# The prologue's last steps in another order, three pieces of w3 summed in weight slots, and the first clip ahead of the delta outputs

## The chip, the cores and the metric

The kernel runs on the 8 cores of one Trainium2 chip. Each core computes one of eight sequences; they share nothing but the memory. The metric is the device time of the slowest core in microseconds. The chip has two dies, cores 0 to 3 and cores 4 to 7. "Granted clock" is the share of TensorE's full 2.4 GHz that the chip lets it have in a stretch.

## The reference

Per core x is 2048 x 2048 (sequence by channel). A layer norm feeds two branches: a selective scan with 96 channels and 16 states, and a feed-forward net with ternary weights.

```python
xn = layernorm(x)
# branch 1
u = silu(conv3(layernorm'(xn) @ in_proj_W.T) + conv_b)      # 2048 x 96
dbc = u @ x_proj_W.T                                        # 6 + 16 + 16 columns
delta = softplus(dbc[:, :6] @ dt_proj_W.T + dt_proj_b) * 0.001
s = (selective_scan(u, delta, A, B, C) + u * D) @ out_proj_W.T + layernorm'(xn)
# branch 2
weight_quant(w) = clip(round(w * scale), -1, 1) / scale,  scale = 1 / mean(|w|)
h = silu(bitlinear(xn, w1)) * bitlinear(xn, w3)             # hidden 5632
g = silu(bitlinear(h, w2))
out = x + s * g
```

No product with w1, w3 or w2 can start before the mean of |w| over that whole matrix (46 MB each in float32) is known.

## The kernel before

**Stages.** The prologue goes over 16 row tiles of x (`t` = 0 to 15): statistics and normalising on VectorE, transposes and `in_proj` on TensorE, evictions on ScalarE. Beside it w1 is read once, in pieces of 128 x 2048 float32 (1 MB), to sum |w1|. Then the main phase runs over `UNITS`. A unit is 16 accumulating products of 128 x 512 into one PSUM bank: `a` units are w1 (hidden block `hb`, 128 of 512 rows `t % 4`, 512 columns of x `t // 4`), `b` units are w3. Units 0 to 79 are `a` units of five blocks of w1; their results are gated by SiLU and stored to `a_scr`, since w3's mean isn't known yet. Its sum is taken meanwhile, piece by piece. Then come the `b` units, the scan beside them, and at the end the products with w2.

**What sets the order.** All five engines run lists written out by hand, with semaphores between them. The lists of weight pieces are made at the top of the file: `PRO[t]` (w1 pieces summed beside row tile t), `TAIL` (the last seven of the summed w1 pieces, three of them by ScalarE, `m`, four by VectorE, `v`), `D1` (block 0 of w1 in four pieces, kept in their slots, since they are both summed and scaled), and `AFTER[u]`, the pieces that stand behind unit u: sums of w3 (`m`), and pieces to be quantised (`q`). Each piece is loaded by SyncE's queue in that order into `stg`, a ring of `NSTG` = 5 slots, and a load waits for its slot's earlier piece: `s_vs` (summed by VectorE), `s_pc` (passed by ScalarE) or `s_q2` (clipped by VectorE).

A piece is quantised in two steps: ScalarE scales and rounds it to int16 (`scale_piece`), VectorE clips it to fp8 into `wq` (`clip_piece`), which holds four blocks of w1 and w3. In the prologue `wq` holds the transposed tiles `zT`, up to the last `in_proj`.

**The end of the prologue.** `ip_out(g)` moves 512 columns of the in_proj result to `xin`. The convolution (three VectorE instructions, `s_cv`) gives `ucv`, ScalarE's SiLU follows (`s_u`), TensorE's four x_proj products (`s_pj`), VectorE's `bcd_out(j)` (`s_pje`), four `delta_in(j)` on TensorE and four `delta_out(j)` on VectorE into `spt`. `onesm` products spread a row factor over the partitions, and ScalarE copies them to `sxe` (`s_sxl`). `mean_sum`, `mean_total` and `mean_scale` turn the sums of |w1| into the scale. Of the first six units (`NB` = 6 banks) the 96 products are done by quarters `q` of the contraction, since the four pieces of block 0 are clipped one after the other. Units 6 and on are done one by one. Their banks come free with VectorE's multiplication `at<-ps,at` (`s_av`), whose result goes into a ring of `NG` = 8 buffers, is gated by ScalarE and stored to `a_scr`; the buffer comes free when the store has landed.

## Time and profile before

| | |
|---|---|
| median of 3 runs | 2080.04 us (2074.97 to 2199.23) |
| the profiled execution | 2079.31 us |
| its span, slowest core (core 1) | 2077.8 us |
| spans of the eight cores | 2054.7 to 2077.8 us |
| busy: TensorE, VectorE, ScalarE, GpSimd | 95%, 70%, 48%, 23% |
| data moved | 543.27 MB, 261 GB/s in the mean |

The time of an execution is a little more than the span from the first to the last instruction. A busy share is a mean over stages with different limits; the prologue ends at about 223 us of the 2078.

### The profile page before, as it was taken

The page shows a single profiled execution, that of the slowest core. Times are in us where ns is not written, and L with a number is a line of the kernel's source. Part 1 is how long each engine was busy: PE and PEld are TensorE (multiplying, and loading weights), DVE is VectorE, ACT ScalarE, POOL GpSimd, SP SyncE. Part 2 cuts the span into 40 slices and gives each one's busy share as a digit, 9 for nine tenths or more (in the row PEclk, how much of TensorE's full clock was granted, in tenths as well). Part 3 has the DMA queues.
Part 4 walks back from the last instruction along what each step waited for, and adds up shares of the span by engine and source line. Part 5 has one row for each costly group of instructions (what it writes and reads, how often), then busy time and mean ns, then how long its engine had stood idle before and what let it go on. Part 6 is the DMA issues. An engine that isn't in the chain of part 4 may idle for free.

```text
span 2077.8 us, 28339 instructions; the slowest of 8 cores (2054.7 to 2077.8 us)
## 1 busy us (share of the span) xinstructions
PE 1970.1 (95%) x9382; PEld 957.7 (46%) x9382; DVE 1449.8 (70%) x1670; ACT 995.7 (48%) x987; POOL 468.1 (23%) x445
## 2 busy tenths in 40 slices
PE   3777899999999999999999999999999999999998
PEld 3776344444444444444444444444444444444443
DVE  6996324234898887676764666688977876788785
ACT  3886567565222224666664545552343433334341
POOL 0001001000233334242420776282011011111101
PEclk7877799999999999999999999999999999999999
DMA  9997899997799997999987898984475758857561
GB/s 295 333 337 248 255 323 308 325 313 249 249 293 280 289 290 245 278 289 306 303 286 267 278 330 281 329 277 150 148 246 178 237 200 256 291 184 250 181 222 61
DMA packets 155117, 543.27 MB, mean 261 GB/s; under 512 B 22364, under 2 KB 67420, under 8 KB 118908
## 3 DMA queue, kind: packets, MB, share of 16 engines
q1 hardware_dynamic: 57212, 371.92, 55.5%
q0 software_dynamic: 29152, 85.63, 13.5%
q10 hardware_dynamic: 68608, 83.91, 11.7%
q8 instruction: 77, 1.26, 0.3%
q14 instruction: 68, 0.56, 0.1%
HBM read 445.82 MB, written 95.55 MB: 261 GB/s over the span
## 4 chain that ended last, share of the span: by engine, by line
PE 62%; DMA 11%; DVE 10%; ACT 5%; DVEq 5%; issue 4%; SPq 1%; ACTq 1%; POOLq 0%
PE ps L873 33%; PE ps L921 25%; DMA stg<-w2B 5%; DMA at<-a_scr 3%; DVEq L1275 3%; PE ps L984 2%; DVE ps L1281 2%; DMA stg<-w1B 2%; DVE at L1326 1%; ACT stg L1408 1%; DMA h_scr<-at 1%; DVE at L1274 1%; ACT stg L1412 1%; PE ps L794 1%; DVEq L1324 1%
## 5 line engine op out<-in xcount | busy, mean ns | idle before, releaser
L873 PE MATMUL ps<-qx,wq 128*128 128x512 bf16 x5632 | 1228.0, 381 | 14.5 <-DVE at L1274 7.3
L873 PEld LDWEIGHTS ps<-qx,wq 128*128 128x128 fp8e4 x5632 | 551.9, 98 | 688.6 <-issue 47.0
L1412 ACT ACTIVATE stg<-stg,th 128x2048 int16<-128x2048 f32 x132 | 261.9, 1996 | 159.9 <-DVE ps L1283 36.0
L1527 ACT ACTIVATE at<-at,th 128x512 f32<-128x512 f32 x176 | 126.4, 718 | 295.8 <-DVE at L1262 292.6
L1408 ACT ACTIVATE stg<-stg 128x2048 f32<-128x2048 f32 x120 | 228.7, 1911 | 66.0 <-DMA stg<-w2B 30.9
L1274 DVE TENSOR_TENSOR at<-ps,at 128x512 f32<-128x512 f32 x176 | 120.8, 686 | 196.4 <-ACT at L1527 136.7
L921 PE MATMUL ps<-at,qx 128*128 128x512 fp8e4 x1056 | 235.8, 379 | 1.9 <-ACT qx L1428 1.9
L1145 DVE TENSOR_TENSOR stg<-stg,ev 128x1536 int16<-128x1536 f32 (+1 forms) x120 | 191.8, 1621 | 36.5 <-DMA stg<-h_scr 35.1
L1262 DVE TENSOR_TENSOR at<-ps,at 128x512 f32<-128x512 f32 x128 | 87.6, 687 | 183.7 <-PE ps L873 125.0
L921 PEld LDWEIGHTS ps<-at,qx 128*128 128x128 f16 x1056 | 103.3, 98 | 132.0 <-issue 11.5
L1281 DVE SCALAR_TENSOR_TENSOR ps<-at,ps 128x512 f32<-128x512 f32 x172 | 119.7, 696 | 16.2 <-issue 0.4
L1114 DVE TENSOR_SCALAR wq<-stg 128x2048 fp8e4<-128x2048 int16 x88 | 123.9, 1408 | 8.7 <-ACT stg L1412 8.7
L1283 DVE TENSOR_TENSOR ps<-ps,at 128x512 f32<-128x512 f32 x172 | 120.4, 700 | 12.8
L668 POOL DMA_DIRECT2D at<-bc_scr x32 | 19.6, 614 | 470.0 <-DVE at L1332 459.0
L1428 ACT ACTIVATE qx<-stg 128x1536 f16<-128x1536 int16 (+1 forms) x60 | 82.4, 1376 | 44.7 <-DVE stg L1145 44.7
L819 PE MATMUL ps<-ident,at 128*128 128x128 f32 x256 | 43.3, 341 | 57.5 <-ACT wq L1393 41.0
L1542 ACT ACTIVATE at<-at,A_sb 96x1024 f32<-96x1024 f32 x32 | 36.0, 1147 | 127.8 <-issue 48.3
L921 PE MATMUL ps<-qx 128*128 128x512 fp8e4 x352 | 80.3, 385 | 4.5 <-DVE at L1187 4.5
L682 POOL TENSOR_TENSOR ev<-ev,at 96x1024 f32<-96x1024 f32 x32 | 75.7, 2364 | 38.8 <-DVE at L1332 38.3
L715 POOL TENSOR_TENSOR at<-at 96x1024 f32<-96x1024 f32 x32 | 77.2, 2412 | 21.2 <-DMA at<-bc_scr 19.1
L1428 ACT ACTIVATE stg<-stg 128x1536 f16<-128x1536 int16 (+1 forms) x32 | 44.0, 1376 | 62.7 <-DVE stg L1145 61.7
L1585 ACT ACTIVATE at<-at,hsd 128x512 f32<-128x512 f32 x48 | 34.4, 716 | 80.0 <-DVE at L1187 80.0
(169 smaller groups left out, 1973.0 us busy)
## 6 DMA issues: line engine op xcount, KB each, us to landing
stg<-w2B SPq DMA_DIRECT2D x88, 1024.0 KB, 12.0
stg<-w1B SPq DMA_DIRECT2D x84, 1024.0 KB, 13.1
stg<-w3B SPq DMA_DIRECT2D x84, 1024.0 KB, 12.4
stg<-h_scr SPq DMA_DIRECT2D x60, 768.0 KB, 6.0
h_scr<-at ACTq DMA_DIRECT2D x176, 256.0 KB, 9.7
stg<-h_scr SPq DMA_DIRECT2D x60, 640.0 KB, 5.8
at<-bc_scr POOLq DMA_DIRECT2D x64, 384.0 KB, 9.7
a_scr<-at ACTq DMA_DIRECT2D x72, 256.0 KB, 15.6
```

The source lines that it names most:

```text
L873: return pe.matmul(bank(u)[:], wq_s((m, hb))[:, j:j + 128], qx[:, o:o + 512], start=(c == 0), stop=(c == NCC - 1))
L921: ins = pe.matmul(ps_t[:], lhs[:, c, :], rhs[:, c * 512:(c + 1) * 512], start=(first and c == 0), stop=(last and c == KH - 1), skip_group_ ...
L1114: v.tensor_scalar(dst, src, -1.0, 1.0, ALU.max, ALU.min, saturate=False).then_inc(s_q2, 1)
L1145: v.tensor_tensor(hsi_s(n, m).rearrange("p (k c) -> p k c", c=256), hst_s(n, m).rearrange("p (k c) -> p k c", c=256), ev[:, P * 256:(P + 1 ...
L1262: v.tensor_tensor(gs(ga), bank(u)[:], sxrow(u, t // 4), ALU.mult).then_inc(s_av, 1)
L1274: v.tensor_tensor(gs(g), bank(u)[:], gs(g), ALU.mult).then_inc(s_eb, 1)
L1281: v.scalar_tensor_tensor(mx[:], gs(g), -1.0, mx[:], ALU.mult, ALU.max)
L1283: v.tensor_tensor(mx[:], mx[:], gs(g), ALU.max).then_inc(s_hm, 1)
L1408: sc.activation(stg_s(p), stg_s(p), AF.Abs, accum_out=mcol(p)).then_inc(s_pc, 1)
L1412: sc.activation(stgi(p), stg_s(p), AF.Copy, scale=wscale(PIECES[p][1])).then_inc(s_pc, 1)
L1428: sc.activation(d[:, k * 256:(k + m) * 256], hsi_s(n, m), AF.Copy).then_inc(s_hv, 1)
L1527: sc.activation(gs(g), gs(g), AF.Silu, scale=winv("1")).then_inc(s_ea, 1)
```

## The change

Five things change.

1. The last part of the prologue is in another order on TensorE, VectorE and ScalarE. The convolution is done in two parts, columns 0 to 1535 ahead of the last `ip_out`, and the rest behind it, and the SiLU likewise. The `onesm` products are four of 512 columns, in banks 4 to 7, ahead of the x_proj products. ScalarE's three `TAIL` sums stand further ahead. `ucv` and `delta` change places in `at`.
2. `delta_in` 0 and 1 use banks 6 and 7 and stand behind `mean_total`; `delta_in` 2 and 3 stand behind the 96 products of the first six units, and their `delta_out` behind VectorE's unit 5.
3. The first clip stands directly behind `mean_scale`, and `delta_out` 0 and 1 between the clips.
4. Three w3 pieces (`XTRA`) leave the ring: they are loaded into `wq`, into the places of blocks 1 to 3, once the last `in_proj` is done, and ScalarE sums them there behind the four scalings.
5. ScalarE's two passes over `spt` move from ahead of the main loop to behind unit 6.

```diff
-_pick = {_free[(i * (len(_free) - 1)) // 43] for i in range(44)}
+_pick = {_free[(i * (len(_free) - 1)) // 40] for i in range(41)}
+XTRA = _m3[:3]
+_m3 = _m3[3:]
...
+xtra = lambda i: wqf[:, (i + 1) * 2048:(i + 2) * 2048]
...
+        sy.wait_ge(s_ip, NT)
+        for i, (_, m, b, q) in enumerate(XTRA):
+            sy.dma_start(out=xtra(i), in_=wsrc[m][b, q]).then_inc(s_xt[i], 16)
...
+        for i in range(len(XTRA)):
+            sc.wait_ge(s_xt[i], 16)
+            sc.activation(xtra(i), xtra(i), AF.Abs, accum_out=wsum(XTRA[i])).then_inc(s_pc, 1)
...
+        v.wait_ge(s_zt, 4 * NT)
+        conv(0, 3 * HB)
         ip_out(NT // 4 - 1)
...
+        conv(3 * HB, L)
...
+                if u == NB - 1:
+                    delta_out(2)
+                    delta_out(3)
...
+            if u == NB:
+                sc.wait_ge(s_pje, 8)
+                sc.activation(delta, spt, AF.Relu, scale=0.001)
+                sc.drain()
+                sc.activation(spt, spt, AF.Abs)
```

How the lists stand, first **TensorE** from the `onesm` products to the first weight products. Before (L850 `onesm`, L857 x_proj, L843 `delta_in`, L839 `mean_total`, L873 weight products):

```order
L850 MATMUL ps<-at,onesm 128x128 [waits s_zev,s_sxs]
L850 MATMUL ps<-at,onesm 128x128 [waits s_sxs] x15
L857 MATMUL ps<-at,xprojT_sb 38x512 [waits s_u,s_sxl]
L857 MATMUL ps<-at,xprojT_sb 38x512 x3
L843 MATMUL ps<-at,dtT_sb 96x512 [waits s_qev,s_pje]
L843 MATMUL ps<-at,dtT_sb 96x512 [waits s_pje]
L839 MATMUL ps<-th,onesm 128x1 [waits s_pje,s_msum]
L843 MATMUL ps<-at,dtT_sb 96x512 x2
L873 MATMUL ps<-qx,wq 128x512 [waits s_pje,s_q2]
```

And with the change (L865, L870, L856, L850 and L883 in the same roles):

```order
L865 MATMUL ps<-at,onesm 128x512 [waits s_qev,s_sxs]
...
L870 MATMUL ps<-at,xprojT_sb 38x512 [waits s_zev,s_u]
L870 MATMUL ps<-at,xprojT_sb 38x512 [waits s_u] x3
L850 MATMUL ps<-th,onesm 128x1 [waits s_pje,s_msum]
L856 MATMUL ps<-at,dtT_sb 96x512 [waits s_pje,s_sxl]
L856 MATMUL ps<-at,dtT_sb 96x512
L883 MATMUL ps<-qx,wq 128x512 [waits s_q2]
...
L856 MATMUL ps<-at,dtT_sb 96x512 [waits s_pje] x2
L883 MATMUL ps<-qx,wq 128x512 [waits s_av]
```

Two `delta_in` have moved behind the first 96 weight products, and x_proj no longer waits for `s_sxl`.

On **VectorE**, from the convolution to the clips. Before (L1224 to L1229 convolution, L1204 and L1082 sums of w1, L1209 `bcd_out`, L1063 `mean_sum`, L1214 `delta_out`, L1114 clip):

```order
L1037 TENSOR_SCALAR ev<-ps,sm 96x512 [waits s_ip]
L1224 TENSOR_SCALAR at<-ev,sm 96x2048 [waits s_cst]
...
L1209 COPY at<-ps 38x512 [waits s_pj] x4
L1082 TENSOR_REDUCE mtmp<-stg 128x1 [waits s_stg2]
L1214 TENSOR_SCALAR at<-ps,sm 96x512 [waits s_pj]
L1082 TENSOR_REDUCE mtmp<-stg 128x1 [waits s_stg3]
L1214 TENSOR_SCALAR at<-ps,sm 96x512 [waits s_pj]
L1063 TENSOR_REDUCE th<-mtmp 128x1 [waits s_pc]
...
L1214 TENSOR_SCALAR at<-ps,sm 96x512 [waits s_pj] x2
L1114 TENSOR_SCALAR wq<-stg 128x2048 [waits s_pc,s_ip] x4
```

And with the change:

```order
L1231 TENSOR_SCALAR at<-ev,sm 96x1536 [waits s_cst,s_zt]
...
L1049 TENSOR_SCALAR ev<-ps,sm 96x512 [waits s_ip]
L1231 TENSOR_SCALAR at<-ev,sm 96x512
...
L1221 COPY at<-ps 38x512 [waits s_pj]
L1094 TENSOR_REDUCE mtmp<-stg 128x1 [waits s_stg3]
L1075 TENSOR_REDUCE th<-mtmp 128x1 [waits s_pc]
L1221 COPY at<-ps 38x512 [waits s_pj]
...
L1126 TENSOR_SCALAR wq<-stg 128x2048 [waits s_pc,s_ip]
L1226 TENSOR_SCALAR at<-ps,sm 96x512 [waits s_pj]
L1126 TENSOR_SCALAR wq<-stg 128x2048 [waits s_pc,s_ip]
L1226 TENSOR_SCALAR at<-ps,sm 96x512 [waits s_pj]
```

No `delta_out` stands ahead of the sum of means or of the first clip any more.

On **ScalarE**, from the last evictions of the row tiles on. Before (L1393 `z_out`, L1401 `q_out`, L1475 copies to `sxe`, L1408 sums, L1481 SiLU of `ucv`):

```order
L1401 ACTIVATE qx<-ps 128x8x128 [waits s_qt] x2
L1475 ACTIVATE at<-ps 128x512 [waits s_sxm] x4
L1476 ACT_TABLE_LOAD
L1408 ACTIVATE stg,mtmp<-stg 128x2048 [waits s_stg1]
L1408 ACTIVATE stg,mtmp<-stg 128x2048 [waits s_stg2]
L1408 ACTIVATE stg,mtmp<-stg 128x2048 [waits s_stg3]
L1481 ACTIVATE at<-at 96x2048 [waits s_cv]
```

And with the change (L1430 sums, L1423 `q_out`, L1500 and L1507 the SiLU's two parts, L1504 copies):

```order
L1430 ACTIVATE stg,mtmp<-stg 128x2048 [waits s_stg1]
L1423 ACTIVATE qx<-ps 128x8x128 [waits s_qt] x2
L1430 ACTIVATE stg,mtmp<-stg 128x2048 [waits s_stg2]
L1498 ACT_TABLE_LOAD
L1500 ACTIVATE at<-at 96x1535 [waits s_cv]
L1430 ACTIVATE stg,mtmp<-stg 128x2048 [waits s_stg3]
L1504 ACTIVATE at<-ps 128x512 [waits s_sxm] x4
L1507 ACTIVATE at<-at 96x513 [waits s_cv]
```

The three sums, for which the loads of block 0's last pieces wait, stand ahead of the copies.

## Rows read from the trace of the kernel before

**Rows 1.** TensorE in order of time: start, us busy, instruction, idle before

```profile
189.80 4.45 PE L850 MATMUL ps<-at,onesm 128*128 128x128 f32 x32
204.09 6.88 PE L857 MATMUL ps<-at,xprojT_sb 96*38 96x512 f32 x8 [9.85 <-ACT at L1481]
210.90 2.35 PE L843 MATMUL ps<-at,dtT_sb 6*96 6x512 f32 x4
...
217.39 3.72 PE L843 MATMUL ps<-at,dtT_sb 6*96 6x512 f32 x4
223.25 77.00 PE L873 MATMUL ps<-qx,wq 128*128 128x512 bf16 x317 [2.14 <-DVE wq L1114]
...
299.66 201.53 PE L873 MATMUL ps<-qx,wq 128*128 128x512 bf16 x933
```

**Rows 2.** VectorE in order of time, same columns

```profile
174.75 6.67 DVE L1204 TENSOR_REDUCE mtmp<-stg 128x1 f32<-128x2048 f32 x3
190.08 0.75 DVE L1037 TENSOR_SCALAR ev<-ps,sm 96x512 f32<-96x512 f32 x1 [8.66 <-PE ps L794]
...
194.84 2.35 DVE L1229 SCALAR_TENSOR_TENSOR at<-ev,sm,at 96x2047 f32<-96x2047 f32 x1
...
211.08 0.68 DVE L1209 COPY at<-ps 38x512 f32<-38x512 f32 x1 [0.89 <-PE ps L857]
...
214.54 1.20 DVE L1082 TENSOR_REDUCE mtmp<-stg 128x1 f32<-128x1024 f32 x1
...
216.56 0.20 DVE L1063 TENSOR_REDUCE th<-mtmp 128x1 f32<-128x45 f32 x1 [0.17 <-issue]
...
221.89 2.35 DVE L1114 TENSOR_SCALAR wq<-stg 128x2048 fp8e4<-128x2048 int16 x2
```

**Rows 3.** ScalarE in order of time, same columns

```profile
196.25 1.91 ACT L1408 ACTIVATE stg<-stg 128x2048 f32<-128x2048 f32 x1
...
201.95 1.89 ACT L1481 ACTIVATE at<-at 96x2048 f32<-96x2048 f32 x1
...
212.40 1.06 ACT L1490 ACTIVATE wq<-stg 128x1024 f32<-128x1024 f32 x1 [5.51 <-DMA stg<-w1B]
...
218.74 7.68 ACT L1412 ACTIVATE stg<-stg,th 128x2048 int16<-128x2048 f32 x4 [5.18 <-DVE th L1077]
```

**Rows 4.** Stretches of core 1: busy us by engine, granted clock, DMA share, GB/s

```profile
104.00:108.00 4.00, 4.00 (x40) 3.98 (x39) 3.70 (x4) 4.00 (x5) 0.00 (x0) 0.81 1.02 326
188.00:200.00 12.00, 6.24 (x48) 6.03 (x46) 9.60 (x6) 7.42 (x9) 0.00 (x0) 0.73 0.05 20
216.00:220.00 4.00, 3.09 (x5) 1.44 (x6) 1.55 (x6) 1.26 (x1) 0.83 (x2) 0.50 0.98 199
228.00:260.00 32.00, 32.00 (x123) 13.27 (x122) 7.06 (x10) 19.28 (x20) 0.00 (x0) 0.81 0.84 269
260.00:270.00 10.00, 10.00 (x46) 4.43 (x44) 2.10 (x4) 7.46 (x8) 0.00 (x0) 0.95 0.93 284
360.00:380.00 20.00, 20.00 (x95) 9.03 (x93) 6.87 (x7) 10.83 (x12) 2.36 (x1) 1.00 1.01 324
```

**Rows 5.** The same of core 3 (first row) and core 7 (second)

```profile
228.00:260.00 32.00, 32.00 (x150) 14.49 (x148) 10.91 (x14) 22.12 (x24) 0.00 (x0) 1.00 0.91 281
...
260.00:270.00 10.00, 10.00 (x45) 4.38 (x44) 2.72 (x4) 7.22 (x7) 0.00 (x0) 0.93 0.89 299
```

**Rows 6.** Span and mean granted clock of a core

```profile
core 3: 2058.8 us, clock 0.982
```

**Rows 7.** VectorE's multiplication of units 39 and 55, in order of time

```profile
370.08 0.69 DVE L1262 TENSOR_TENSOR at<-ps,at 128x512 f32<-128x512 f32 x1 [2.76 <-PE ps L873]
...
437.24 0.69 DVE L1262 TENSOR_TENSOR at<-ps,at 128x512 f32<-128x512 f32 x1 [3.32 <-DMA a_scr<-at]
```

**Rows 8.** 260 to 520 us: waits (total, times, longest); 260 to 420: landing

```profile
DVE at L1262 <- DMA a_scr<-at: 58.7, 21, 6.1
...
stg<-w3B SPq DMA_DIRECT2D x26, 1024.0 KB, 14.7
```

More of the change, by code:

```diff
@@ L362, in mcol, with wsum @@
     def mcol(p):
-        kind, m, b, q = PIECES[p]
+        return wsum(PIECES[p])
+    def wsum(piece):
+        kind, m, b, q = piece
         i = MC0[m] + (b if m == "2" else 4 * b + q)
@@ L416, in build_core_program @@
     bcd_sb = at[0:2 * NST + RK, 8 * KB:16 * KB]
-    ucv = at[0:D, 32 * KB:40 * KB]
+    ucv = at[0:D, 0:8 * KB]
     at8 = at[:].bitcast(F8)
@@ L460, in build_core_program @@
     s_stg = [SEM(f"s_stg{i}") for i in range(NSTG)]
+    s_xt = [SEM(f"s_xt{i}") for i in range(len(XTRA))]
     s_gset = SEM("s_gset")
@@ L842, in delta_in @@
         def delta_in(j):
[L843 removed]
+            if j >= 2:
+                pe.wait_ge(s_pje, 4 + j - 1)
+            pe.matmul(ps[6 + j % 2][0:D, :], dtT_sb[2 * NST:2 * NST + RK, :],
                       bcd_sb[2 * NST:2 * NST + RK, j * 512:(j + 1) * 512],
                       start=True, stop=True).then_inc(s_pj, 1)
[L847 to L855 removed]
+        pe.wait_ge(s_qev, 2 * NT)
+        for j in range(4):
+            pe.wait_ge(s_sxs, 4 * j + 4)
+            if j >= 2:
+                pe.wait_ge(s_ipe, j + 1)
+            pe.matmul(ps[4 + j][:], onesm[:], sxd[:, j * 512:(j + 1) * 512],
+                      start=True, stop=True).then_inc(s_sxm, 1)
+        pe.wait_ge(s_zev, 4 * NT)
         for j in range(4):
+            pe.wait_ge(s_u, 1 + j // 2)
             pe.matmul(ps[j][0:2 * NST + RK, :], xprojT_sb[:],
                       ucv[:, j * 512:(j + 1) * 512], start=True, stop=True).then_inc(s_pj, 1)
[L859 removed]
+        pe.wait_ge(s_pje, 1)
+        mean_total(1, "1", 0)
+        pe.wait_ge(s_pje, 4)
+        pe.wait_ge(s_sxl, 4)
         for j in range(2):
[L861 removed]
             delta_in(j)
[L863 to L867 removed]
         def gemm(u, c, m, hb):
@@ L882, in _ @@
                     ins.then_inc(s_mm, 1)
+        for j in range(2, 4):
+            delta_in(j)
         def row_turn(j):
@@ L1213, in delta_out, with conv @@
             v.wait_ge(s_pj, 4 + j + 1)
-            v.tensor_single_scalar(spt[:, j * 512:(j + 1) * 512], ps[4 + j][0:D, :],
+            v.tensor_single_scalar(spt[:, j * 512:(j + 1) * 512], ps[6 + j % 2][0:D, :],
                                    dtb_c, ALU.add).then_inc(s_pje, 1)
+        def conv(a, b):
+            lo, ro = max(a, 1), max(a - 1, 0)
+            v.tensor_scalar(ucv[:, a:b], xin[:, a:b], convw_c(1), convb_c, ALU.mult, ALU.add)
+            v.drain()
+            v.scalar_tensor_tensor(ucv[:, lo:b], xin[:, lo - 1:b - 1], convw_c(0),
+                                   ucv[:, lo:b], ALU.mult, ALU.add)
+            v.drain()
+            v.scalar_tensor_tensor(ucv[:, ro:b - 1], xin[:, ro + 1:b], convw_c(2),
+                                   ucv[:, ro:b - 1], ALU.mult, ALU.add
+                                   ).then_inc(s_cv, 1)
         vs = list(VSUM)
@@ L1234, in _ @@
         dual_sum(D1[0])
-        for j in range(4):
-            bcd_out(j)
+        bcd_out(0)
+        bcd_out(1)
         dual_sum(D1[2])
+        bcd_out(2)
+        dual_sum(D1[3])
+        mean_sum("1")
+        bcd_out(3)
+        mean_scale(1, "1")
+        clip_piece(D1[0])
         delta_out(0)
-        dual_sum(D1[3])
+        clip_piece(D1[1])
         delta_out(1)
-        mean_sum("1")
-        mean_scale(1, "1")
-        delta_out(2)
-        delta_out(3)
-        for p in D1:
-            clip_piece(p)
+        clip_piece(D1[2])
+        clip_piece(D1[3])
         for u in range(NU):
@@ L1471, in _ @@
         z_out(NT - 1)
+        tm = [p for p in TAIL if PIECES[p][0] == "m"]
+        sum_piece(tm[0])
         q_out(NT - 1)
+        sum_piece(tm[1])
+        sc.preload_act_table_set("silu_and_others")
+        sc.wait_ge(s_cv, 1)
+        sc.activation(ucv[:, 0:3 * HB - 1], ucv[:, 0:3 * HB - 1], AF.Silu).then_inc(s_u, 1)
+        sum_piece(tm[2])
         for j in range(4):
             sc.wait_ge(s_sxm, j + 1)
-            sc.activation(sxe[:, j * 512:(j + 1) * 512], ps[j][:], AF.Copy).then_inc(s_sxl, 1)
-        sc.preload_act_table_set("silu_and_others")
-        for p in TAIL:
-            if PIECES[p][0] == "m":
-                sum_piece(p)
-        sc.wait_ge(s_cv, 1)
-        sc.activation(ucv, ucv, AF.Silu).then_inc(s_u, 1)
+            sc.activation(sxe[:, j * 512:(j + 1) * 512], ps[4 + j][:], AF.Copy
+                          ).then_inc(s_sxl, 1)
+        sc.wait_ge(s_cv, 2)
+        sc.activation(ucv[:, 3 * HB - 1:L], ucv[:, 3 * HB - 1:L], AF.Silu).then_inc(s_u, 1)
         sc.wait_ge(s_ip, NT)
```

43 lines of the change are left out of this document (8 added, 35 removed).

## The prediction

> **What bounds the kernel now.** I read the share of busy time first, then the time-ordered rows of each engine between 165 and 265 us, then the granted clock by core. TensorE is busy 95% of the span, and once its first weight product of the main phase has started at 223.25 us it runs on without a gap, in pieces of 77.00 and 201.53 us [rows 1]. So what brings that start forward brings the end forward, unless the supply of weights or the clock takes it back. Ahead of the start TensorE is not the bound: it waits 9.85 us for ScalarE's SiLU of `ucv`, and 2.14 us for the first clip [rows 1].
>
> The chain of waits through that stretch: in_proj ends at 189.8, when `onesm` follows [rows 1]; `ip_out` at 190.08, the convolution to 197.2 [rows 2]; ScalarE sums three pieces from 196.25 and only then does the SiLU, from 201.95 to 203.8 [rows 3]; four x_proj products from 204.09, two `delta_in` [rows 1]; the rest of the reductions of w1 on VectorE and the sum of means at 216.56 [rows 2]; four scalings on ScalarE from 218.74 [rows 3]; the clip at 221.89 [rows 2]. VectorE stands idle for 8.66 us ahead of 190.08 [rows 2], and the DMA engines are at 0.05 of their time from 188 to 200 us [rows 4], since the slots of `stg` wait for sums that stand late in ScalarE's order.
>
> **The change, part by part.**
>
> *Convolution in two parts.* It takes 6.4 us now, from the end of `ip_out` at 190.83 to 197.19 [rows 2]. Its first 1536 columns need `ip_out` 0 to 2 alone, long done: three quarters, 4.8 us, go from 181.4 (174.75 + 6.67, the end of three reductions) to 186.2, inside the idle 8.66 us, and cost nothing. Behind `ip_out` a quarter is left, 1.6 us, with some 0.4 for three more starts: 2.0. It ends at 190.85 + 2.0 = 192.85.
>
> *ScalarE's order.* The SiLU of the first 1535 columns starts at 186.2 and takes three quarters of 1.89 us [rows 3]. The sums of the pieces in slots 1 and 2 move from 196.25 [rows 3] and the 2.1 us behind it to about 179.3 and 183.3, the third to about 188. Slot 1's sum now stands ahead of the last two `q_out`; it ends at 181.3, and TensorE's turn for the first of them not before, so that costs nothing. The SiLU of the last columns ends at about 195.7, behind four copies of `sxe` that follow TensorE's `onesm` products (4.45 us from 189.80 [rows 1]; 4 products of 512 columns in place of 16 of 128 are the same columns). TensorE's x_proj for the first half no longer waits for that: it goes from 194.3. Four products took 6.88 us [rows 1] at a clock near 0.50, where four at 0.81 make 4.2: done between 198.5 and 201.2, each before VectorE wants it.
>
> *Loads of the last w1 pieces.* They wait for those sums. D1[3] was issued as the third sum ended, at 202.05, and ScalarE used it at 212.40 [rows 3]: 10.3 us. Now that sum ends at 189.9, so it is there at 200.2, and wanted at 201.5.
>
> *VectorE to the sum of means*, now the longest chain: from 192.85 `tail_sum` and `dual_sum`, 2.2 us each (6.67/3), to 197.25; two `bcd_out` of 0.68 to 198.6; `dual_sum` to 200.8; `bcd_out` to 201.5; the half `dual_sum` of 1.20 to 202.7 [rows 2]; the sum of means at 202.8. It was 216.56.
>
> *From there to TensorE.* Before, 223.25 − 216.56 = 6.69 us, since two `delta_out` stood ahead of the clip. Now 2.18 to the start of the scaling, 1.92 for the first one (7.68/4) [rows 3], 0.1, 1.22 for the clip (221.89 to 223.11) and 0.14: 5.6 us. The fourth `bcd_out` falls into the time in which VectorE waits for TensorE's total. The start is at 202.8 + 5.6 = 208.4, 14.8 us earlier. TensorE's two `delta_in` ahead of it are done by 207.8 even at the 3.72 us that two take [rows 1]. The later clips come 1.9 us apart and TensorE wants them at least 5 us apart (24 products each), so the `delta_out` between them cost nothing.
>
> *What comes back.* `delta_in` 2 and 3 stand behind the first six units, where TensorE has no idle time: all of it is on the path. Two took 2.35 us in one place and 3.72 in another [rows 1], this one at a granted clock of 0.50 [rows 4]. Their new place is at 0.81, so I take the lower end, 2.3 us; the sum moves by 1.1 us by the other. Less than nothing it can't be. Their `delta_out` (0.75 us each) and ScalarE's two passes over `spt` fall into idle time between units: VectorE waits 2.76 of each 3.45 us [rows 7]. The three extra sums on ScalarE, 6.3 us from 213.1 (four scalings behind 205.4), are over by 219.4, and the first unit's result comes at about 230: hidden. They would cost only beyond 10 us.
>
> *The clock.* From 228 to 260 us core 1 is granted 0.81, between the two levels, and from 260 to 270 it is 0.95, so the full 2.4 GHz from about 262.6 [rows 4]. Core 1 has 0.81 already at 104 us [rows 4]. Core 7 shows 0.93 in the same ten us, core 3 is at 1.00 from 228 on [rows 5] and has the shorter span, 2058.8 [rows 6]; the slowest cores are those that are held down. If that stretch ends at the same 262.6, the time won is worked off at 0.81: (14.8 − 2.3) × 0.81 = 10.1 us.
>
> **Sum.** The profiled execution took 2079.3 us, 1.5 more than its span of 2077.8. 2079.3 − 10.1 = **2069.2 us**. The median of the three runs before is 0.7 above that execution, the fastest 4.3 below it.
>
> **What is late next.** VectorE up to the sum of means, and 1.3 us behind it the landing of D1[3].
>
> **The supply of weights.** From 360 to 380 us the DMA engines are full, 1.01 of their time and 324 GB/s [rows 4], and it shows. Unit 39's result is taken on time at 370.08, unit 55's at 437.24, where 370.08 + 16 × 3.45 = 425.3 would be [rows 7]. The lag of 11.9 us comes from waits for stores of `at` to `a_scr`, 58.7 us in all [rows 8]. With six banks TensorE stalls beyond 5 × 3.45 − 0.7 = 16.6 us. If it ran 10.1 us ahead of an unchanged supply, the lag would be 22.0 and it would stall for 5.4 us. Against it: three pieces, 3.15 MB or 9.7 us at 324 GB/s, leave this stretch for the hole from 188 to 200 us, and the last w1 pieces start in it too. I take no stall.
>
> **Rivals.**
> (a) The forecast, 2069.2; with the other end of `delta_in` and 1 us on either side for the chain, 2068 to 2072. Chance 0.62.
> (b) The 0.81 stretch isn't bound to 262.6 us but ends with the work, or holds fewer cores. Then 14.8 − 2.3 = 12.5 us are won: 2066.8 or less. For it: core 3. Against it: cores 1 and 7, on different dies, are let go within the same ten us. 0.14.
> (c) The supply takes back 5.4 us: 2074.6. Speaks for it: rows 8; against: the hole. 0.08.
> (d) D1[3] lands late, because the three extra transfers share its time. At the 14.7 us of the full stretch [rows 8] it comes at 204.6, ScalarE's half sum (1.25 us) ends at 205.9, and the sum of means moves by 3.1 us, −2.5 at 0.81: 2071.7. 0.06.
> (e) The start stays where it is: ScalarE's moved sums wait for their pieces and hold up `q_out`, and TensorE with it. That needs 15 us of waiting for pieces issued at 167 to 177: 2079. 0.04.
> (f) Slower: the denser start keeps cores 1 and 7 at 0.81 beyond 262.6 us. Each us more costs 0.19; the gain is gone after 53 (at 316), and a hold to 500 us costs 45: 2114. For it: the limit came in the prologue at 104 us, under load; against it: it went with TensorE busy for 38 us. 0.04.
> The other 0.02 are for what I don't see.
>
> **Numbers.** The range takes in (a), (c) and (d), and (b) to 3 us beyond its sum for the spread of the runs before: 2064 to 2077. About 2% (42 us) is what a measurement of this kernel can tell from no change. No case gains 42 us, and (f) loses it only if held beyond 530 us: 0.01 faster, 0.97 the same, 0.02 slower.
>
> **What the profile after should show.** First weight product near 208.4 us; about 5 us of gap in TensorE behind x_proj; no DMA hole from 190 to 200; the extra sums between 213 and 220; two `delta_in` of some 1.15 us behind the first 96 products; a granted 0.81 to about 262.6 on the slow cores; unit 55's result taken less than 12 us late. A start later than 211 us, gaps of TensorE before 500 us, or another length of the 0.81 stretch would prove a step wrong.

## The result, and the profile after

| | before | after |
|---|---|---|
| median, 19 runs each, on the same chip | 2081.49 us | 2074.15 us (2059.54 to 2335.29) |
| the profiled execution, its span | 2079.31, 2077.8 us | 2072.63, 2071.1 us |
| first weight product, mean of eight cores | 221.1 us | 206.3 us |
| from the start of `onesm` to it, mean | 32.6 us | 20.5 us |

The ratio of after to before is 0.9957, 95% interval 0.9936 to 0.9978: 8.9 us less (4.6 to 13.3), a real gain, but within 2%. The ratio leaves out the disturbed executions, which the ranges of single times still contain. Forecast were 2069.2 us and a gain of 10.1 us (0.9951).

The spans of the cores come first. The slowest is core 6 now, and it is 30 us behind the fastest:

```profile
core 2: 2040.8 us, clock 0.987
...
core 6: 2071.1 us, clock 0.973
```

TensorE of core 6 in order of time (start, us busy, instruction, idle before; `th` is the sum of means), which answers to [rows 1]:

```profile
185.88 4.38 PE L865 MATMUL ps<-at,onesm 128*128 128x512 f32 x8
190.19 4.40 PE L870 MATMUL ps<-at,xprojT_sb 96*38 96x512 f32 x8
199.99 0.56 PE L850 MATMUL ps<-th,onesm 128*128 128x1 f32 x2 [5.39 <-DVE th L1075]
200.68 3.69 PE L856 MATMUL ps<-at,dtT_sb 6*96 6x512 f32 x4
205.75 27.17 PE L883 MATMUL ps<-qx,wq 128*128 128x512 bf16 x94 [1.38 <-DVE wq L1126]
232.84 2.42 PE L856 MATMUL ps<-at,dtT_sb 6*96 6x512 f32 x4
235.60 259.72 PE L883 MATMUL ps<-qx,wq 128*128 128x512 bf16 x1128 [0.33 <-issue]
```

The 9.85 us of waiting ahead of x_proj [rows 1] are gone, 5.39 us of waiting for the sum of means have come behind it. The two `delta_in` cut the weight products at 232.84, and up to w3's mean total (the product that sums w3's means, L850) at 495.34 no other gap follows.

VectorE, which answers to [rows 2], same core and columns:

```profile
172.84 6.67 DVE L1216 TENSOR_REDUCE mtmp<-stg 128x1 f32<-128x2048 f32 x3
...
182.47 1.81 DVE L1236 SCALAR_TENSOR_TENSOR at<-ev,sm,at 96x1535 f32<-96x1535 f32 x1
186.17 0.75 DVE L1049 TENSOR_SCALAR ev<-ps,sm 96x512 f32<-96x512 f32 x1 [1.89 <-PE ps L805]
...
188.45 0.75 DVE L1236 SCALAR_TENSOR_TENSOR at<-ev,sm,at 96x512 f32<-96x512 f32 x1
...
195.48 2.29 DVE L1094 TENSOR_REDUCE mtmp<-stg 128x1 f32<-128x2048 f32 x1 [0.70 <-DMA stg<-w1B]
...
199.64 0.20 DVE L1075 TENSOR_REDUCE th<-mtmp 128x1 f32<-128x45 f32 x1
...
203.99 1.23 DVE L1126 TENSOR_SCALAR wq<-stg 128x2048 fp8e4<-128x2048 int16 x1 [2.37 <-ACT stg L1434]
```

The long part of the convolution lies in what was an idle 8.66 us; 1.89 of it is left. Behind `ip_out` the rest ends at 189.2.

ScalarE, which answers to [rows 3]:

```profile
179.34 1.97 ACT L1430 ACTIVATE stg<-stg 128x2048 f32<-128x2048 f32 x1
...
184.37 1.48 ACT L1500 ACTIVATE at<-at 96x1535 f32<-96x1535 f32 x1 [1.68 <-DVE at L1236]
185.76 1.89 ACT L1430 ACTIVATE stg<-stg 128x2048 f32<-128x2048 f32 x1
...
190.85 0.62 ACT L1507 ACTIVATE at<-at 96x513 f32<-96x513 f32 x1
...
198.26 1.06 ACT L1516 ACTIVATE wq<-stg 128x1024 f32<-128x1024 f32 x1 [4.44 <-DMA stg<-w1B]
...
201.82 7.68 ACT L1434 ACTIVATE stg<-stg,th 128x2048 int16<-128x2048 f32 x4 [2.41 <-DVE th L1089]
209.40 1.90 ACT L1533 ACTIVATE wq<-wq 128x2048 f32<-128x2048 f32 x1
```

The third sum ends at 187.7 and D1[3] is there at 198.26, 10.6 us later, where the half sum on VectorE wants it at 198.28. The three extra sums follow the scalings without a wait (209.40 to 215.1).

Stretches of core 6, which answer to [rows 4] (busy us by engine, granted clock, DMA share, GB/s):

```profile
130.00:134.00 4.00, 3.65 (x33) 3.45 (x32) 3.70 (x6) 4.00 (x10) 0.00 (x0) 0.95 1.01 342
134.00:138.00 4.00, 4.00 (x40) 3.98 (x39) 3.84 (x6) 4.00 (x4) 0.00 (x0) 0.81 0.98 338
...
188.00:200.00 12.00, 6.61 (x14) 1.64 (x12) 11.08 (x11) 5.68 (x9) 0.00 (x0) 0.75 0.99 339
...
260.00:270.00 10.00, 9.91 (x38) 4.13 (x38) 1.39 (x2) 6.32 (x7) 0.00 (x0) 0.81 0.97 324
288.00:292.00 4.00, 3.91 (x16) 1.63 (x15) 0.69 (x1) 2.50 (x3) 0.00 (x0) 0.81 0.48 180
292.00:296.00 4.00, 4.00 (x19) 1.78 (x18) 0.69 (x1) 2.70 (x3) 0.00 (x0) 0.95 1.00 282
```

Two things are to be seen. The DMA engines are full from 188 to 200 us (0.99). Before it was 0.05 on core 1, an extreme: the eight cores of before have 0.03 to 0.61 there. And the 0.81 stretch runs from 134 to about 293 us on this core, not to 262.6. Of core 2, the fastest, the same view shows the full clock all through the start of the main phase:

```profile
228.00:260.00 32.00, 32.00 (x147) 14.25 (x146) 10.50 (x15) 27.02 (x29) 0.00 (x0) 1.00 1.02 336
```

**Where the time went, slowest core against slowest core.** The first product of core 6 is 17.5 us ahead of that of core 1 before, and the span only 6.7 us shorter. From the first product to w3's mean total core 1 took 278.0 us (223.25 to 501.23), core 6 takes 289.6 (205.75 to 495.34): 11.6 given back there. The 0.81 explains most of it: core 1 had 39 us of it in that stage (to 262.6), core 6 has 87 (to 293), and 48 us more at a loss of 0.19 are 9.1; the `delta_in` gap is 2.76 us. From there to w2's mean total it is 629.3 against 627.7 us, in the rest together 2.4 less. So one pair of profiles shows a net 6.7 in which the change, the clock and chance are mixed, and the experiments compare eight cores each.

### The profile page after: what moved, and what is told of

It reads as the page before. It is cut to its first block, busy times and chain, and to the rows that moved or that the text cites. A ratio compares the mean times of both kernels' runs of the same rounds, so it can differ in the third digit from the quotient of the medians.

```text
span 2071.1 us, 28176 instructions; the slowest of 8 cores (2040.8 to 2071.1 us)
## 1 busy us (share of the span) xinstructions
PE 1968.9 (95%) x9244; PEld 955.1 (46%) x9358; DVE 1454.6 (70%) x1673; ACT 994.2 (48%) x988; POOL 470.3 (23%) x445
## 3 DMA queue, kind: packets, MB, share of 16 engines
q10 hardware_dynamic: 68608, 83.91, 11.7%
## 4 chain that ended last, share of the span: by engine, by line
PE 61%; DMA 12%; DVE 11%; DVEq 6%; issue 5%; ACT 4%; SPq 1%; ACTq 1%; POOLq 0%
PE ps L883 33%; PE ps L933 25%; DVEq L1297 4%; DMA stg<-w2B 4%; DMA stg<-w1B 4%; DMA at<-a_scr 3%; PE ps L996 2%; DVE ps L1303 2%; DVE at L1348 2%; DVE at L1296 1%; ACT stg L1430 1%; DVE wq L1126 1%; DVEq L1346 1%; DVE stg L1157 1%; ACT stg L1434 1%
## 5 line engine op out<-in xcount | busy, mean ns | idle before, releaser
L883 PE MATMUL ps<-qx,wq 128*128 128x512 bf16 x5518 | 1231.8, 383 | 21.7 <-DVE at L1296 7.8
L883 PEld LDWEIGHTS ps<-qx,wq 128*128 128x128 fp8e4 x5632 | 554.1, 99 | 698.2 <-issue 77.5
L1430 ACT ACTIVATE stg<-stg 128x2048 f32<-128x2048 f32 x117 | 222.9, 1909 | 50.2 <-DMA stg<-w2B 23.5
L933 PEld LDWEIGHTS ps<-at,qx 128*128 128x128 f16 x1056 | 103.2, 98 | 132.2 <-issue 11.5
L1303 DVE SCALAR_TENSOR_TENSOR ps<-at,ps 128x512 f32<-128x512 f32 x172 | 119.8, 696 | 16.2 <-issue 0.4
## 6 DMA issues: line engine op xcount, KB each, us to landing
stg<-w2B SPq DMA_DIRECT2D x88, 1024.0 KB, 11.5
a_scr<-at ACTq DMA_DIRECT2D x72, 256.0 KB, 17.5
```

The lines of the kernel that those rows point to most:

```text
L883: return pe.matmul(bank(u)[:], wq_s((m, hb))[:, j:j + 128], qx[:, o:o + 512], start=(c == 0), stop=(c == NCC - 1))
L933: ins = pe.matmul(ps_t[:], lhs[:, c, :], rhs[:, c * 512:(c + 1) * 512], start=(first and c == 0), stop=(last and c == KH - 1), skip_group_ ...
L1303: v.scalar_tensor_tensor(mx[:], gs(g), -1.0, mx[:], ALU.mult, ALU.max)
L1430: sc.activation(stg_s(p), stg_s(p), AF.Abs, accum_out=mcol(p)).then_inc(s_pc, 1)
```

## The experiments

The times between marks are means over the eight cores of a profile. "Start" is the time from the start of `onesm` to the first weight product. All ratios are against the kernel before on the same chip; the experiments themselves ran on several chips, 1 to 4 on one, 5 to 7 on a second, the two kernels of 8 on a third and their second profiles on a fourth.

| | start, us | first product to w3's mean total, us | ratio, 95% interval |
|---|---|---|---|
| before | 32.6 | 276.0 | |
| before, again | 32.7 | 278.6 | |
| before, extra pieces alone | 32.7 | 274.1 | 1.000 (0.9974 to 1.0027) |
| before, new addresses alone | 32.3, 32.8 | 276.4, 275.6 | 0.9999 (0.9977 to 1.0022) |
| after | 20.5 | 281.4 | 0.9957 (0.9936 to 0.9978) |
| after, again | 19.4 | 290.6 | 0.9968 (0.9944 to 0.9992) |
| without the extra pieces | 20.4 | 284.5 | 0.9970 (0.9948 to 0.9991) |
| late sums | 26.9 | 280.9 | 0.9991 (0.9962 to 1.0021) |
| one-part convolution | 23.7 | 280.2 | 0.9970 (0.9955 to 0.9985) |
| the same, old addresses | 23.6, 23.7 | 279.1, 285.0 | 0.9963 (0.9931 to 0.9994) |
| `delta_in` ahead | 19.6 | 285.9 | 0.9965 (0.9947 to 0.9983) |
| `delta_out` first | 20.4 | 283.8 | 0.9971 (0.9947 to 0.9995) |

### 1. Without the extra pieces

```diff
-XTRA = _m3[:3]
-_m3 = _m3[3:]
+XTRA = []
...
-_pick = {_free[(i * (len(_free) - 1)) // 40] for i in range(41)}
+_pick = {_free[(i * (len(_free) - 1)) // 43] for i in range(44)}
```

> The changed kernel with the three w3 pieces put back behind units 0 to 74 (44 pieces in the ring there, none in the weight slots); all else as changed. From onesm to the first weight product the changed kernel takes 20.5 us in the mean of its cores, the kernel before 32.6. Forecast's theory (the reorder makes the start, the extra pieces only feed the supply): the start stays within 1 us of the changed kernel's, the result of unit 55 is taken 5 to 12 us later than on time (changed: 0.6 to 6.0 by core; before: 7.1 to 11.9), its largest lag comes near the 16.6 us from which TensorE stalls, and the time is that of the changed kernel or up to 3 us more. Rival, the supply takes back what it isn't given: TensorE shows gaps before 500 us and 5 us or more of the gain are gone. Rival, the extra transfers hurt: the start comes 1 to 3 us earlier without them.

The start stays (20.4 us). But on cores that have the full clock from the first product on, the stage to w3's mean total takes 279 to 283 us, where after takes 273 to 275. Before takes 271 on its cores 4 and 5 and 274 to 277 on cores 2 and 3. TensorE of core 1, at the full clock from 212 us on, in order of time:

```profile
230.47 147.80 PE L882 MATMUL ps<-qx,wq 128*128 128x512 bf16 x684
381.03 55.41 PE L882 MATMUL ps<-qx,wq 128*128 128x512 bf16 x256 [2.76 <-DVE wq L1125]
438.09 45.92 PE L882 MATMUL ps<-qx,wq 128*128 128x512 bf16 x212 [1.64 <-DVE wq L1125]
486.45 0.35 PE L849 MATMUL ps<-th,onesm 128*128 128x1 f32 x2 [2.45 <-DVE th L1074]
```

Three gaps, 6.85 us in all: twice for the clip of the next w1 block, once for the sum of w3's means. The result of unit 55 is taken 5 to 9 us late on six cores, as was expected. Seven of the eight cores have such gaps, 31.9 us together, 4.0 per core; after has 1.8 us together (0.31 on core 1, 1.47 on core 3) and its repetition none. So the three pieces, where they are now, keep TensorE from waiting. It isn't the mechanism of the forecast's rival (c), banks that come free late; the ring of `stg` slots is late as a whole. Its size (0 to 7.8 us by core) is near the 5.4 us that (c) gave. The ratio, 0.9970, doesn't tell this kernel from after; the gaps are what shows it.

That the earlier start brings these gaps is not shown, since kernels with the late start have them too. Core 2 of before (first line) waits for a clip, and core 7 of before with the new addresses (second line) for the sum of w3's means:

```profile
395.52 102.86 PE L873 MATMUL ps<-qx,wq 128*128 128x512 bf16 x459 [3.77 <-DVE wq L1114]
...
503.07 0.56 PE L839 MATMUL ps<-th,onesm 128*128 128x1 f32 x2 [6.14 <-DVE th L1063]
```

Over the eight cores together, before has 9.2 us of such waits (on four cores; core 1, on which the forecast was built, has none), its repetition none, and before with the new addresses alone 30.8 and 16.2. Of the five profiles with the three pieces in the ring only the repetition of before is free of them; with the pieces out, nine profiles have 0 to 3.8 us, with either start and either addresses. Whether the start, the new addresses or the execution sets their size while the pieces are in the ring stays open, since no kernel has the early start, the old addresses and the pieces in the ring.

### 2. The extra pieces alone

The kernel before, with the three pieces taken out of the ring, loaded into `wq` behind the last in_proj and summed by ScalarE ahead of its main loop; the rest as before.

```diff
+XTRA = _m3[:3]
+_m3 = _m3[3:]
...
+        sy.wait_ge(s_ip, NT)
+        for i, (_, m, b, q) in enumerate(XTRA):
+            sy.dma_start(out=xtra(i), in_=wsrc[m][b, q]).then_inc(s_xt[i], 16)
...
+        for i in range(len(XTRA)):
+            sc.wait_ge(s_xt[i], 16)
+            sc.activation(xtra(i), xtra(i), AF.Abs, accum_out=wsum(XTRA[i])).then_inc(s_pc, 1)
```

> The kernel before with only the three w3 pieces moved into the weight slots, loaded behind the last in_proj and summed behind ScalarE's two passes over spt. Forecast's theory: the start stays at 32 to 33 us behind onesm, the lag of unit 55 falls by 4 to 8 us from before's 7.1 to 11.9, TensorE never waited for it, and the time is unchanged within 1 us. Rival: the supply cost time in the main phase already, and 3 us or more are won here. Rival: the extra loads, which SyncE's queue starts ahead of or between the last w1 pieces' neighbours, delay the start by over 1 us.

Start 32.7 us, ratio 1.000. The lag of unit 55 falls to 0 to 5.7 us on the eight cores, from 7.1 to 11.9 before (4.6 to 9.3 in its repetition). TensorE's waits for a clip or for the sum of w3's means are gone: none here, where the two profiles of before have 9.2 and 0 us over eight cores. So the expectation that TensorE never waits there in the kernel before was wrong for four cores of its first profile. The time shows no gain: what the pieces are worth alone is 1.1 us per core or nothing by the traces, and less than the interval can show. Put back into the changed kernel they cost 4.0 us per core (experiment 1).

### 3. ScalarE's sums left behind the `sxe` copies

```diff
-        tm = [p for p in TAIL if PIECES[p][0] == "m"]
-        sum_piece(tm[0])
         q_out(NT - 1)
-        sum_piece(tm[1])
...
-        sum_piece(tm[2])
         for j in range(4):
             sc.wait_ge(s_sxm, j + 1)
...
+        for p in TAIL:
+            if PIECES[p][0] == "m":
+                sum_piece(p)
         sc.wait_ge(s_cv, 2)
```

> The changed kernel with ScalarE's three TAIL sums put back behind the four copies to sxe (the convolution and the SiLU stay in two parts). They then end near 197 us in place of 187.6, so D1[1] to D1[3] are asked for 9 to 13 us later. Theory that the landing of the last w1 pieces decides the start: the DMA hole from 188 on comes back, the interval from onesm to the first weight product grows from 20.5 to 27 to 30 us and 6 us or more of the gain are lost. Rival, VectorE's chain decides and the pieces only ride along: it grows by 3 us at most.

Start 26.9 us (25.0 to 27.8), 6.4 more than after, and the ratio 0.9991 isn't told from 1. On core 5 the DMA engines are idle from 192 to 196 us (a share of 0.00), as was expected; ScalarE's third sum ends at 199.1, and D1[3] lands at 208.7, which VectorE's chain now waits for, after a long wait for D1[2]:

```profile
205.13 2.29 DVE L1094 TENSOR_REDUCE mtmp<-stg 128x1 f32<-128x2048 f32 x1 [7.78 <-DMA stg<-w1B]
207.33 0.67 DVE L1221 COPY at<-ps 38x512 f32<-38x512 f32 x1
208.69 1.22 DVE L1094 TENSOR_REDUCE mtmp<-stg 128x1 f32<-128x1024 f32 x1 [0.68 <-DMA stg<-w1B]
```

The place of three sums in ScalarE's list, through the loads that wait for them, is worth about half of the whole step at the start.

### 4. The convolution in one part

```diff
-        conv(0, 3 * HB)
         ip_out(NT // 4 - 1)
         v.drain()
-        conv(3 * HB, L)
+        conv(0, L)
```

and the SiLU in one part likewise, behind the copies.

> The changed kernel with the convolution and the SiLU in one part each, behind the last ip_out. The convolution then ends 3.5 us later on VectorE and the SiLU and x_proj wait for it. Theory that VectorE's chain decides: the interval from onesm to the first weight product grows from 20.5 by 3 to 3.5 us. Theory that the landing of D1[2] and D1[3] decides: by 0 to 2.8 us, least on the cores on which VectorE waited longest for D1[2] (core 1, 2.7 us; core 3, 2.3 us). In time about 2 us more, within the noise.

Start 23.5 to 24.0 us on all eight cores, mean 23.7, 3.2 more than after. The spread of after (19.1 to 23.4) is gone, since VectorE is the last of the chain again on every core and the loads have time. Its convolution takes 6.2 us behind `ip_out` on core 1 (189.36 to 195.55) where after's takes 2.2 (187.01 to 189.2). Of the 4.0 saved, 3.2 arrive.

### 5. After again, and before again

> The changed kernel again, for a second profile beside the next three. Two theories on the 0.81 stretch. It has a fixed length: 156 to 160 us once more, on whole pairs of cores (0 and 1, 2 and 3, and so on), wherever it starts; the time on such a core then depends on how much of it falls behind the first weight product. It is bound to an absolute time or to the work: it ends at 262 or at 292 again, or its length changes with the kernel. From onesm to the first weight product 19 to 24 us by core (mean 20.5).

> The kernel before again, for a second profile. From onesm to the first weight product 32 to 33.5 us; from there to the total of w3's means 271 us on a core at full clock. If the stalls of 5 to 12 us between 600 and 900 us, seen on one core of a pair when both run within some 4 us of each other, belong to the kernel as such, they are here too; if the change brought them, they are rarer than the four of eight cores of the changed kernel.

The start of before is reproduced (32.7), that of after is 19.4 us (18.7 to 20.5) in the second profile, so the step at the start is 12.1 in the one pair, 13.3 in the other. What varies more is the 0.81 stretch. In the repetition of after it lasts to between 264 and 332 us, by pairs of cores, and the stage to w3's mean total takes 290.6 us in the mean, 9 us more than in the first profile. On three pairs of after again the stretch has the fixed length of the first theory (102 to 264, 164 to 323 and 172 to 332); cores 4 and 5 have 0.81 from 80 to 294 us, which neither theory had. In the repetition of before it lasts to 295 on four cores. The stalls between 600 and 900 us are there too, on four of its cores, with 1.6 to 3.6 us each. Core 2 of after again, the latest begin and end that any profile shows:

```profile
170.00:174.00 4.00, 3.06 (x30) 2.81 (x29) 3.70 (x4) 2.47 (x5) 0.00 (x0) 0.87 1.06 365
174.00:178.00 4.00, 4.00 (x36) 4.00 (x34) 3.82 (x5) 3.96 (x7) 2.72 (x5) 0.81 0.52 188
328.00:332.00 4.00, 4.00 (x16) 1.63 (x15) 3.86 (x3) 0.00 (x0) 0.00 (x0) 0.81 0.95 348
332.00:336.00 4.00, 4.00 (x20) 1.82 (x19) 1.49 (x4) 2.56 (x3) 2.19 (x4) 0.98 0.80 278
```

### 6. All `delta_in` ahead of the first product

`delta_in` 0 and 1 go into TensorE's wait for the sum of means, 2 and 3 into its wait for the first clip, where 0 and 1 stand now; four `delta_out` between and behind the clips.

```diff
-        pe.wait_ge(s_pje, 1)
-        mean_total(1, "1", 0)
-        pe.wait_ge(s_pje, 4)
         pe.wait_ge(s_sxl, 4)
         for j in range(2):
+            pe.wait_ge(s_pje, j + 1)
+            delta_in(j)
+        mean_total(1, "1", 0)
+        pe.wait_ge(s_pje, 4)
+        for j in range(2, 4):
             delta_in(j)
...
+                if q == 0 and u == 4:
+                    pe.wait_ge(s_pje, 8)
```

> The changed kernel with all four delta_in ahead of the first weight product: 0 and 1 behind x_proj, ahead of the total of the means, 2 and 3 behind it, and delta_out 2 and 3 between and behind the clips. My theory: TensorE is idle there (5.4 us behind x_proj), so the start stays within 0.5 us of the changed kernel's 20.5 us behind onesm, the hole of 2.0 to 2.8 us behind the first 96 products goes, and the stretch from the first weight product to the total of w3's means falls from 274 to 271.5 us on a core at full clock: 2 to 2.8 us less in all. Rival: the products of units 4 and 5 must wait for delta_out 2 and 3, whose banks they use, or the total comes later: the gain is under 1 us.

Start 19.6 us, near the 19.4 of after's repetition on the same chip. TensorE of core 7, in order of time:

```profile
191.84 4.40 PE L868 MATMUL ps<-at,xprojT_sb 96*38 96x512 f32 x8
196.17 2.35 PE L854 MATMUL ps<-at,dtT_sb 6*96 6x512 f32 x4
203.54 0.56 PE L850 MATMUL ps<-th,onesm 128*128 128x1 f32 x2 [5.02 <-DVE th L1075]
204.13 3.70 PE L854 MATMUL ps<-at,dtT_sb 6*96 6x512 f32 x4
208.91 31.44 PE L883 MATMUL ps<-qx,wq 128*128 128x512 bf16 x111 [1.09 <-DVE wq L1126]
```

No gap follows the first 96 products. With each core's 0.81 time taken off at 0.19, the stage to w3's mean total takes 270.9 to 271.7 us by core, 271.4 in the mean, where the two profiles of after have 273.8 and 273.9: 2.4 us less, nearly all that the gap of 2.7 cost. A wait of 0.64 us for a `delta_out` comes instead on one core, ahead of unit 4. The ratio (0.9965) can't tell 2 us from after's.

### 7. The same with all `delta_out` ahead of the first clip

```diff
-        clip_piece(D1[0])
-        delta_out(0)
-        clip_piece(D1[1])
-        delta_out(1)
-        clip_piece(D1[2])
-        delta_out(2)
-        clip_piece(D1[3])
-        delta_out(3)
+        for j in range(4):
+            delta_out(j)
+        for p in D1:
+            clip_piece(p)
```

> As the run with all delta_in ahead, but VectorE does the four delta_out ahead of the first clip, as the kernel before did. My sum gave this part of the change 1.1 us (5.6 us in place of 6.69 from the sum of means to the start). VectorE is idle for 2.4 us ahead of the first clip, in which two or three delta_out fit; the fourth has to wait for delta_in 3, which ends about when the clip could start. So the start comes 0.5 to 1.5 us later than in the other. Rival: all four hide and the start is the same to 0.2 us.

Start 20.4 us, 0.8 more. VectorE of core 5: three `delta_out` fit into its wait for the first scaling, the fourth doesn't.

```profile
203.86 2.06 DVE L1226 TENSOR_SCALAR at<-ps,sm 96x512 f32<-96x512 f32 x3
206.66 0.75 DVE L1226 TENSOR_SCALAR at<-ps,sm 96x512 f32<-96x512 f32 x1 [0.74 <-PE ps L854]
207.33 2.35 DVE L1126 TENSOR_SCALAR wq<-stg 128x2048 fp8e4<-128x2048 int16 x2
```

The 0.6 us wait of experiment 6 is gone, so nearly nothing is won or lost on the whole. "First clip ahead of the delta outputs" is worth 0.8 us at the start in this kernel; in after, with two `delta_in` late, it wasn't tried by itself.

### 8. The addresses alone, and without them

In the profiles a second give-back seemed to stand between w3's and w2's mean total, where the `b` units and the scan share `at`. A core without a wait takes 617.1 us there. Above it the eight cores together lost 13.7 and 9.5 us in the two profiles of before, and 35.9 and 19.9 in those of after, with TensorE waiting for VectorE and VectorE for loads from `a_scr`. The change also moved `ucv`, `delta`, `Bn` and `Cn` in `at`, so I tried the one-part convolution with the old addresses (the first diff), and before with the new ones (the second), twice each.

```diff
-    delta = at[0:D, 32 * KB:40 * KB]
+    delta = at[0:D, 0:8 * KB]
...
-    ucv = at[0:D, 0:8 * KB]
+    ucv = at[0:D, 32 * KB:40 * KB]
```

```diff
-    delta = at[0:D, 0:8 * KB]
+    delta = at[0:D, 32 * KB:40 * KB]
...
-    ucv = at[0:D, 32 * KB:40 * KB]
+    ucv = at[0:D, 0:8 * KB]
```

> The kernel after with the convolution in one part, and with ucv, delta, Bn and Cn at the old addresses of at. What is in question is the time from the first product of w3's mean total to that of w2, 617.1 us on a core without a wait: above it the eight cores together have lost 13.7 and 9.5 us in the two profiles of the kernel before, 35.9, 19.9 and 17.4 in those of after, its repetition and the one-part convolution. Theory 'places' (the new addresses make the stores and loads of at collide): the loss is 8 to 14 us here. Theory 'earlier start' (TensorE is some 10 us further ahead of an unchanged supply by transfers): 17 to 36, as in the other kernels that start early. Theory 'chance' (which core of a pair gives way varies by execution): anything between 9 and 37. From the start of onesm to the first weight product 23.6 us as with the one-part convolution in the new places; time against the kernel before 0.995 to 0.998 by 'earlier start' and 'chance', 0.001 lower by 'places'.

> The kernel before, with nothing changed but the addresses: ucv at 0, delta at 32 KB, Bn and Cn moved with them. Theory 'places': the loss above 617.1 us between the mean totals of w3 and w2 rises from 9.5 to 13.7 us (eight cores together) to 18 to 36, and the time is 1 to 3 us above before (1.000 to 1.002). Theory 'earlier start': the loss stays at 9 to 14 and the time is that of before. Theory 'chance': anything between. From onesm to the first weight product 32.7 us by all.

> A second profile of the one-part convolution with the old addresses. The first lost 11.9 us above 617.1 between the mean totals of w3 and w2, all eight cores together. Theory 'places': 8 to 14 us again. Theory 'chance': it may be anything from 9 to 37, and one value above 17 here rules 'places' out.

> A second profile of the kernel before with the new addresses alone. The first lost 20.1 us in the same stage, against 13.7 and 9.5 in the two profiles of before. Theory 'places': 18 us or more again. Theory 'chance': anything from 9 to 37, and a value below 14 rules 'places' out.

With the old addresses 11.9 and then 19.6 us, with the new ones alone 20.1 and then 13.2. The first pair spoke for the addresses, the second turned it round, and by what was written down ahead of it the addresses are out for this stage. The ratio of the addresses alone is 0.9999. Over all profiles the five with a late start lose 9.5 to 20.1 us (mean 13.7), the nine with an early start 11.9 to 37.3 (mean 24.1): 1.3 us per core between the means, with ranges that overlap. An earlier start that finds the same transfers fits, but no run isolates it, and it stays open.

## Why the prediction held, and where it didn't

**The start of the first weight product** was forecast 14.8 us earlier. It came 12.1 us earlier by the mean of after's first profile, 13.3 by the second. Absolute times give 14.8 and 11.5 (221.1 to 206.3, 218.8 to 207.3), since `onesm` itself starts up to 2.5 us earlier or later from one execution to the next; that the first pair gives exactly the forecast figure is luck. So the step was right in kind and 1.5 to 2.7 us too large. By parts:

- *Convolution.* The remainder was put at 2.0 us and takes 2.2 (187.01 to 189.2). Removing the split costs 3.2 us against the 4 that it saves (experiment 4).
- *ScalarE's order and D1[3].* From the third sum's end to D1[3] it is 10.6 us, forecast 10.3. The sums' place is worth 6.4 us (experiment 3).
- *VectorE to the sum of means.* "VectorE up to the sum of means, and 1.3 us behind it the landing of D1[3]" was the order of what is late. That is the step that missed. The two are level, and D1[2], which the forecast didn't cost at all, lands late as well. On core 1 after:

```profile
198.32 2.29 DVE L1094 TENSOR_REDUCE mtmp<-stg 128x1 f32<-128x2048 f32 x1 [2.68 <-DMA stg<-w1B]
...
201.81 1.22 DVE L1094 TENSOR_REDUCE mtmp<-stg 128x1 f32<-128x1024 f32 x1 [0.61 <-DMA stg<-w1B]
```

  This core's start is 23.4 us, the longest of the eight, and core 3's, with 2.33 us of the same wait, 22.1. It is a small form of rival (d), by another piece.
- *From the sum of means to the first product* 5.6 us were forecast; core 6 takes 6.1 (199.64 to 205.75).
- *Taken together,* the sums' place, the split and the first clip's place, 6.4, 3.2 and 0.8 us, make 10.4 of the 12.1 if they add up; no run isolates the rest.
- *TensorE's x_proj* was put at 4.2 us and took 4.40; its wait behind it at about 5, and it is 5.39.

**What comes back.** The two late `delta_in` were put at 2.3 us; they took 2.42, with 0.33 behind them. Experiment 6 shows it from the other side, with 2.4. The extra sums were put at 213 to 219.4 and hidden; they ran from 209.40 to 215.1, hidden.

**The supply.** "I take no stall" held for after but for 1.8 us over eight cores. Unit 39's result is taken on time at 364.19 and unit 55's, the second of the last line's two, at 421.8, where 364.19 + 55.2 = 419.4 would be on time. The lag is 2.4 us on this core and at most 6.0 on any, instead of 11.9:

```profile
364.19 0.69 DVE L1281 TENSOR_TENSOR at<-ps,at 128x512 f32<-128x512 f32 x1 [2.76 <-PE ps L883]
...
421.13 1.40 DVE L1281 TENSOR_TENSOR at<-ps,at 128x512 f32<-128x512 f32 x2 [0.66 <-DMA a_scr<-at]
```

The reason given, that 3.15 MB leave this stretch for the hole from 188 to 200 us, has experiments 1 and 2 behind it: with the pieces back in the ring TensorE waits 4.0 us per core, and with the pieces out alone the lag falls as it does in after. But the forecast read "without a gap" from core 1: in the same profile cores 2 and 3 wait 3.77 and 2.63 us for a clip, so such waits were there before the start moved, and that the earlier start alone would bring a stall stays unshown.

**The clock.** "If that stretch ends at the same 262.6" was wrong for half the cores: it ends at about 293 on cores 4 to 7 of after, and holds none of cores 0 to 3 in the main phase. Rival (b) named cores that aren't held, as 0 to 3 here, though not its 12.5 us, since the slowest core is a held one. Rival (f) had the other half: a hold beyond 262. But it named the denser start as its cause, and that isn't what the profiles show. In every profile each 0.81 stretch that reaches into the main phase was first seen before 176 us, ahead of the first instruction that the change moves (ScalarE's sum at 175.63 us on core 6). Begin and end go together (read from stretches of 3 or 4 us):

| profile, cores | 0.81 begins, us | ends, us |
|---|---|---|
| new addresses alone, 6 and 7 | 94 | 252 |
| before, 0 and 1 | 104 | 263 |
| after again, 0 and 1 | 104 | 264 |
| after, 4 to 7 | 134 | 293 |
| after again, 6 and 7 | 164 | 323 |
| after again, 2 and 3 | 174 | 332 |

It is 158 to 160 us in each row, in kernels with the early and the late start alike. On some cores it lasts longer (before again, cores 0 and 1: from 82 to 295); I take it that it began anew there while it lasted, which the granted clock can't show. No end is later than 332 us, as if no begin came after 174. So the main phase, early or late, doesn't prolong it, and the rest of the term stands: on a held core the time won is worked off at 0.81. For the mean step of 12.1 us that makes (12.1 − 2.8) × 0.81 = 7.5 us, and 9.3 on a core that isn't held; measured are 8.9 (4.6 to 13.3) and, again, 6.6 (1.7 to 11.7).

**Whether the change brings more 0.81.** On a pair of cores that is at full clock at 133 us, a stretch began between 133 and 175 us in 12 of 22 cases in the nine profiles with an early start, and in none of 9 in the five with a late start. The stage to w3's mean total is 7.3 us longer in the mean of the nine (283.5 against 276.2), of which the `delta_in` gap, which seven of the nine have, is about 2 and the earlier start on held cores some 1.5, so that the clock would be worth 3 to 4. The stretch of before again that lasts to 295 us would, if it began anew, have done so near 136 us, with the late start. Nothing that the change moves runs that early, and the addresses are no cause (old ones: 2 of 4 pairs; new ones alone: 0 of 5). The profiles are of different chips, and the mean granted clock of every pair in all the executions that the ratios count gives a larger sample. It falls into two groups, up to 0.975 and from 0.9765 on; in the profiles the first are the pairs with a long stretch. On the chip of experiments 1 to 4 before has the high value in 63 of 108 pairs (58%), the three kernels with an early start in 61 of 120 (51%); on that of experiment 8 before has it in 24 of 56 (43%), the early start in 16 of 28 (57%); on that of experiments 5 to 7 before has it in 6 of 80 and the early start in none of 108. If more than half of the free pairs were caught with the early start, the first two shares would have fallen by more than half. So most of what the profiles seem to show is the chip and chance; a small effect isn't ruled out.

**The size of the whole.** The forecast 10.1 us lies inside the interval, as do 7.5 and 9.3 and rival (b)'s 12.5, so the ratio alone confirms little, and the near agreement is in part luck: the start was put 1.5 to 2.7 us too early and the length of the 0.81 stretch was wrong. The steps were settled by the marks in the traces.

No version beats after beyond doubt: 0.9965 with all `delta_in` ahead against 0.9957 and 0.9968. The traces show 2.4 us less of TensorE's time for it, which these intervals can't confirm.
